# A mixture-of-attention stage reordered: scores, probabilities, gates and the DMA queue's order

**Trace summary.** One profiled execution on the slowest core, in us unless ns is written; L12 is line 12 of the kernel. 1 busy time (PEld: TensorE's weight loads), 2 busy tenths in 40 slices (PEclk: granted clock), 3 DMA queues, 4 the chain that ended last, 5 costly groups with the idle time before them and its releaser, 6 DMA issues.

```text
span 2005.7 us, 40625 instructions
## 1 busy us (share of the span) xinstructions
PE 1869.5 (93%) x15072; PEld 1542.9 (77%) x15072; DVE 1175.1 (59%) x3027; ACT 779.7 (39%) x1697; POOL 344.0 (17%) x342
## 2 busy tenths in 40 slices
PE   6688999999999999999999999999999999999987
PEld 5566878778787877878788787887878787787867
DVE  3637566475656747565574646647565674756544
ACT  2234343344433344344344333434433344434322
POOL 1112021121202112121121202112120211212110
PEclk8579999999999999999999999999999999999988
DMA  3321312323131222312223131232313123230222
GB/s 102 94 72 48 104 32 71 82 80 92 48 95 45 74 82 76 91 44 79 62 80 84 49 102 37 74 82 80 92 46 93 49 74 82 76 95 29 78 51 60
DMA packets 154126, 144.74 MB, mean 72 GB/s; under 512 B 70753, under 2 KB 141802, under 8 KB 149866
## 3 DMA queue, kind: packets, MB, share of 16 engines
q1 hardware_dynamic: 152042, 136.84, 25.2%
q10 hardware_dynamic: 1920, 5.31, 0.8%
HBM read 109.60 MB, written 32.51 MB: 71 GB/s over the span
## 4 chain that ended last, share of the span: by engine, by line
PE 53%; issue 21%; DVE 11%; DMA 4%; POOL 4%; ACT 3%; SPq 2%; DVEq 0%; POOLq 0%; ACTq 0%
PE pa L718 7%; PE pa L734 6%; PE pa L619 4%; PE pa L632 3%; PE pa L519 3%; PE pa L678 2%; PE pa L645 2%; PE p_up L543 2%; SPq L410 2%; PE pa L472 2%; PE pa L507 2%; PE p_acc L557 2%; DMA rel_scratch<-sr 2%; PE p_up L544 2%; PE p_up L545 2%
## 5 line engine op out<-in xcount | busy, mean ns | idle before, releaser
L906 ACT ACTIVATE hid_hi<-gated 128x324 fp32r<-128x324 f32 x256 | 120.3, 470 | 214.9 <-PE p_acc L560 136.3
L557 PE MATMUL p_acc<-hid_hi,w_hi 128*128 128x324 f32 x512 | 193.2, 377 | 4.5 <-DVE hid_lo L1230 3.5
L1104 POOL TENSOR_TENSOR scores_room<-scores_room,s2max 108x486 f32<-108x486 f32 x128 | 128.3, 1002 | 328.9 <-DVE s2max L1319 328.9
L1230 DVE SCALAR_TENSOR_TENSOR hid_lo<-gated,hid_hi 128x324 fp32r<-128x324 f32 x256 | 174.2, 680 | 14.8 <-ACT hid_hi L906 14.8
L793 PE MATMUL pa<-turns,ctxT 128*108 128x256 f32 x768 | 175.2, 381 | 0.5 <-ACT ctxT L1009 0.5
L543 PE MATMUL p_up<-xn_hi,w_hi 128*128 128x324 f32 x512 | 174.4, 341 | 0.0
L1262 DVE SCALAR_TENSOR_TENSOR gated<-p_up,ff_b,gate 128x324 f32<-128x324 f32 x256 | 140.7, 550 | 53.2 <-PE p_up L545 38.8
L734 PE MATMUL pa<-krel,qeT 128*108 128x242 f32 x768 | 163.5, 369 | 0.0
L1370 DVE COPY sr<-pa 108x484 f32<-108x484 f32 x64 | 42.3, 661 | 206.4 <-PE pa L734 206.4
L544 PE MATMUL p_up<-xn_hi,w_lo 128*128 128x324 f32 x512 | 161.4, 315 | 0.0
L545 PE MATMUL p_up<-xn_lo,w_hi 128*128 128x324 f32 x512 | 160.3, 313 | 0.0
(11 more groups left out here) (170 smaller groups left out, 3843.0 us busy)
## 6 DMA issues: line engine op xcount, KB each, us to landing
gate<-gate_scratch SPq DMA_DIRECT2D x224, 162.0 KB, 3.4
rel_scratch<-sr SPq DMA_DIRECT2D x64, 407.5 KB
turns<-moa_qw_in SPq DMA_DIRECT2D x16, 1024.0 KB, 6.8
turns<-moa_ow_in SPq DMA_DIRECT2D x16, 1024.0 KB, 4.9
xT<-x_in SPq DMA_DIRECT2D x16, 588.0 KB, 5.1
turns<-alibi_in SPq DMA_DIRECT2D x16, 410.1 KB
scores_room<-rel_scratch SPq DMA_DIRECT2D x128, 51.3 KB
out<-src ACTq DMA_DIRECT2D x16, 324.0 KB
```

Source lines behind the costliest of these rows:

```text
L557: mm(p_acc[m][:, 0:GT], w2_hi[:, e, cols], hid_hi[:, e % 2, :], start=(e == 0), stop=False)
L1104: nc.gpsimd.tensor_tensor(s1[:, b % 2, c], s1[:, b % 2, c], s1max[:, b % 2, c].unsqueeze(2).broadcast_to((PT, NP, T)), ALU.subtract).then_ ...
L1230: V.scalar_tensor_tensor(hid_lo[:, e % 2, :], gated[:, e % 2, :], 0.0, hid_hi[:, e % 2, :].bitcast(F32), ALU.max, ALU.subtract).then_inc(h ...
```

**Timings so far.**

| what | before |
|---|---|
| median of 3 runs | 2005.21 us (2003.06 to 2005.55) |
| the profiled execution: its own time, its span | 2007.51 us, 2005.7 us |
| TensorE busy | 1869.5 us (93%) |
| VectorE busy | 1175.1 us (59%) |
| ScalarE busy | 779.7 us (39%) |
| GpSimd busy | 344.0 us (17%) |
| mean granted clock of TensorE | 0.965 |

**Task.**

```python
gates = _topk_gates(x @ gate_w, KA)                       # KA = 2 of EA = 8
q = (jnp.einsum('bsd,edh->bseh', x, q_w) + q_b) * HD ** (-0.5)
k = x @ k_w + k_b
v = x @ v_w + v_b
scores = jnp.einsum('bqeh,bkh->beqk', q, k)
rel_s = jnp.einsum('bqeh,rh->beqr', q, rel_table)
scores = scores + jnp.take_along_axis(rel_s, rel_idx[None, None], axis=-1)
p = jax.nn.softmax(scores, axis=-1)
ctx = jnp.einsum('beqk,bkh->bqeh', p, v)
out = jnp.einsum('bqeh,ehd,bqe->bqd', ctx, o_w, gates)
return out + jnp.einsum('bqe,ed->bqd', gates, o_b)
```

**Change tried.** The stores of the relative positions and the loads behind them get another order in the queue; the gates are transposed by TensorE and stored behind the scores of sequence 1; the product with the gates read back goes to another PSUM bank, ahead of the second half of the patches. Fill units move: one more ahead of the attention's projection, one fewer behind it, three between the scores, none directly behind the gate product. VectorE's plain normalisation (`normalise_once`) moves into the gate computation; ScalarE's exponential of a sequence stands behind the copy of the transposed probabilities of the one before it; the output products 0 and 1 stand between the sequences 1, 2 and 3, ahead of `embeddings` and `token_major` of the next group. The memset of the ones stands behind the last normalisation. Cut to its core:

```diff
-GATES_AT = 2
-FILL_LN, FILL_S2 = 7, 4
+FILL_PROJ, FILL_LN = 2, 6
+SR_FILLS = (0, 1, 1, 1)
 # the DMA queue
-                for b in range(NB):
-                    ... store of rel b
-                    if b == 0:
-                        ... store of the gates
-                    else:
-                        rel_back(b - 1)
-                    if b == 1:
-                        ... load of the gates
-                rel_back(NB - 1)
-                fill(FILL_S2 + 2 * NB)
+                fill(SR_FILLS[0])
+                rel_store(0)
+                rel_store(1)
+                ... store of the gates
+                rel_back(0)
+                ... load of the gates
+                fill(SR_FILLS[1])
+                rel_store(2)
+                rel_back(1)
+                fill(SR_FILLS[2])
+                rel_store(3)
+                rel_back(2)
+                fill(SR_FILLS[3])
+                rel_back(3)
+                fill(7)
 # TensorE
-                fill(1)
+                fill(FILL_PROJ)
                 pe.wait_ge(y1_dve.sem, y1_dve.at(g, NB))
-                for b in range(NB):
-                    if b == GATES_AT:
-                        ... transposes of the gates
-                    s2_scores(b)
-                    patches(g + 1)
-                mm(pa[2][0:PT, 0:NB * NP], gate_rows[:, :], ...
-                fill(FILL_S2)
-                for b in range(NB):
-                    fill(1)
-                    p2_transposes(b)
-                    fill(1)
-                    ctx_product(b)
-                    embeddings(g + 1)
-                moa_output(0)
-                    token_major(g + 1)
-                moa_output(1)
-                moa_output(2)
+                fill(SR_FILLS[0])
+                s2_scores(0)
+                fill(SR_FILLS[1])
+                s2_scores(1)
+                gates1_transposed()
+                s2_scores(2)
+                pe.wait_ge(g1T_act.sem, g1T_act.at(g, 1))
+                fill(SR_FILLS[2])
+                s2_scores(3)
+                fill(SR_FILLS[3])
+                    patches(g + 1, (0,))
+                pe.wait_ge(gates_in.sem, gates_in.at(g, 16))
+                mm(pa[3][0:PT, 0:NB * NP], gate_rows[:, :], ...
+                    patches(g + 1, (1,))
+                for b in range(2):
+                    p2_transposes(b)
+                    fill(1)
+                    ctx_product(b, 0)
+                    ctx_product(b, 1)
+                    fill(1)
+                moa_output(0)
+                p2_transposes(2)
+                fill(1)
+                ctx_product(2, 0)
+                half()
+                ctx_product(2, 1)
+                half()
+                p2_transposes(3)
+                moa_output(1)
+                ctx_product(3, 0)
+                half()
+                ctx_product(3, 1)
+                half()
+                    embeddings(g + 1)
+                fill(1)
+                    token_major(g + 1)
+                moa_output(2)
 # ScalarE
-                fill(FILL_S2)
-                for b in range(NB):
-                    if b == 0:
-                        p2_out(b)
-                    if b < NB - 1:
-                        s2_soft(b + 1)
-                    fill(1)
-                    if b:
-                        p2_out(b)
-                    fill(1)
-                    ctx_out(b)
+                for b in range(2):
+                    p2_out(b)
+                    fill(1)
+                    s2_soft(b + 1)
+                    ctx_out(b, 0)
+                    ctx_out(b, 1)
+                    fill(1)
+                s2_soft(3)
+                p2_out(2)
+                fill(1)
+                ctx_out(2, 0)
+                ctx_out(2, 1)
+                fill(1)
+                p2_out(3)
+                ctx_out(3, 0)
+                ctx_out(3, 1)
+                fill(1)
 # GpSimd
-                s2_sum(1)
-                s2_less_max(1)
-                s2_sum(2)
-                for b in range(NB):
-                    if b + 2 < NB:
-                        s2_less_max(b + 2)
-                    if b + 3 < NB:
-                        s2_sum(b + 3)
+                for b in range(1, NB):
+                    s2_sum(b)
+                    s2_less_max(b)
 # VectorE
-                normalise_twice(g, h_res, src, normed, 2, norm_dve, meanwhile=lambda: fill(4))
+                normalise_twice(g, h_res, normed, 2, norm_dve, meanwhile=lambda: fill(4))
+                def once_and_scores():
+                    normalise_once(h_res, src)
+                    s2_out(0)
-                gates_of(T, NB, EA, 1, gates1[:, :, :], gates1_dve, lambda: s2_out(0))
+                gates_of(T, NB, EA, 1, gates1[:, :, :], gates1_dve, once_and_scores)
+                s2_out(1)
+                s2_out(2)
+                fill(SR_FILLS[2])
                 ... positions of sequence 0 added, its maximum taken away
+                s2_out(3)
                 s2_total(0)
+                s2_factor(0)
+                s2_top(1)
+                    hidden(g + 1)
...
-                    ones()
                 normalise(g, moa_x, normed, 4 if do_next else 3, norm_dve, meanwhile=b_end)
+                    ones()
```

More of the change, by code:

```diff
@@ L51 @@
 BIG = 1e30
-FIRST_STEPS, BODY_STEPS = 2, 38
-GATES_AT = 2
-FILL_LN, FILL_S2 = 7, 4
+FIRST_STEPS, BODY_STEPS = 2, 37
+FILL_PROJ, FILL_LN = 2, 6
+SR_FILLS = (0, 1, 1, 1)
 PIECES = [(e, q, (e * T + q) // PT, (e * T + q) % PT, min(T - q, PT - (e * T + q) % PT))
@@ L415, in body, with rel_store @@
                 sp.dma_start(turns[:, :], A["moa_qw"]).then_inc(moa_qw_in.sem, 16)
-                fill(1 + FILL_LN + 1)
+                fill(FILL_PROJ + FILL_LN + 1)
                 sp.wait_ge(qe_ps.sem, qe_ps.at(g, EA))
                 sp.dma_start(turns[:, :], A["moa_ow"]).then_inc(moa_ow_in.sem, 16)
-                for b in range(NB):
+                def rel_store(b):
                     sp.wait_ge(sr_act.sem, sr_act.at(g, 2 * b + 2))
@@ L424, in body @@
                                  sr[:, b, :, T:KW]).then_inc(rel_out[b].sem, 16)
-                    if b == 0:
-                        sp.wait_ge(g1T_act.sem, g1T_act.at(g, 1))
-                        sp.dma_start(gate_dram.ap().rearrange("b e t -> e b t"),
-                                     gates1T.rearrange("e (b t) -> e b t", b=NB)).then_inc(gates_out.sem, 16)
-                    else:
-                        rel_back(b - 1)
-                    if b == 1:
-                        sp.wait_ge(gates_out.sem, gates_out.at(g, 16))
-                        sp.dma_start(gate_rows[:, :], bass.AP(tensor=gate_dram, offset=0,
-                                                              ap=[[PT, NB * NP], [1, PT]])).then_inc(gates_in.sem, 16)
-                rel_back(NB - 1)
-                fill(FILL_S2 + 2 * NB)
+                fill(SR_FILLS[0])
+                rel_store(0)
+                rel_store(1)
+                sp.wait_ge(g1T_act.sem, g1T_act.at(g, 1))
+                sp.dma_start(gate_dram.ap().rearrange("b e t -> e b t"),
+                             gates1T.rearrange("e (b t) -> e b t", b=NB)).then_inc(gates_out.sem, 16)
+                rel_back(0)
+                sp.wait_ge(gates_out.sem, gates_out.at(g, 16))
+                sp.dma_start(gate_rows[:, :], bass.AP(tensor=gate_dram, offset=0,
+                                                      ap=[[PT, NB * NP], [1, PT]])).then_inc(gates_in.sem, 16)
+                fill(SR_FILLS[1])
[7 more added lines that the diff above has]
+                fill(7)
                 if do_next:
@@ L465, in transpose_tiles, with patches @@
                     yield last
-            def patches(g):
+            def patches(g, chunks=range(DC)):
                 pe.wait_ge(x_in.sem, x_in.at(g, 16))
-                for m in range(DC):
+                for m in chunks:
                     for c in range(PC):
@@ L747, in p2_transposes @@
                         last.then_inc(p2T_ps.sem, 1)
-                def ctx_product(b):
-                    for i in range(2):
-                        pe.wait_ge(p2T_act.sem, p2T_act.at(g, 2 * b + i + 1))
-                        if b:
-                            pe.wait_ge(ctx_act.sem, ctx_act.at(g, 2 * (b - 1) + i + 1))
-                        mm(pa[2 + i][:, 0:4 * T], v2[:, b, :], p2T[:, 4 * i * T:4 * (i + 1) * T],
-                           start=True, stop=True).then_inc(ctx_ps.sem, 1)
@@ L768, in body @@
-                if do_next:
-                    pe.wait_ge(sr_act.sem, sr_act.at(g, 2 * NB - 1))
-                    patches(g + 1)
[L771 to L777, removed]
@@ L778, in body, with ctx_product @@
-                fill(FILL_S2)
-                for b in range(NB):
-                    fill(1)
-                    p2_transposes(b)
-                    fill(1)
-                    ctx_product(b)
-                if do_next:
```

(124 more changed lines are left out.)

**After the run.** Change in run time: -1.5%.

The kernel after takes 1974.04 us (median of 4 runs, 1972.15 to 1975.54) against 2004.92 us before: ratio 0.9846, 95% interval 0.9833 to 0.986. That is 30.9 us less.

The account below looks back on a forecast made before the run. TensorE, busy 93% of the span, was taken to bound the kernel. Gains of 8 + 11 + 9 + 9 = 37 us, less 10 us for new waits, made 27 us: 1978 us predicted, range 1948 to 2006.

Parts of the forecast that it names:

- The reordered stage gives back 8 us: Mixture stage: of the 2.0 us a group waited for transposed probabilities, only 0.5 is taken back, 8 us in all.
- The normalisation off the way, 11 us: Plain normalisation, 1.05 us on VectorE, leaves the way to the transposed tokens, where TensorE waited 12.2 us: 11 us.
- One unit more ahead of the projection, 9 us: One more fill unit ahead of the attention's projection covers its wait of 11.0 us: 9 us won.
- The clock, a third of 27 us: Behind the transposed tokens' wait, clock 0.66 for 5 us costs 27 us in all; a third, 9 us, was counted.
- Less 10 us for new waits: Deduction from the summed gains: 10 us for new waits on loads that queue later.
- The strongest way to the other side: Mixture stage without slack waits 0.7 us more per sequence, 42 us; clock drop stays: 2019 us; slower given 0.17.

**Why the prediction was right in the sum and wrong in its parts.**

The main cause of the 30.9 us that the change won is a set of three small moves outside the reordered stage: a normalisation of VectorE taken off the way to the transposed tokens, one unit of filling work put ahead of the projection, and a memset put behind the last normalisation. Done alone on the kernel before, the three gave 1967.80 us against 2007.07 (ratio 0.9788); the reordered mixture stage and DMA queue alone gave 2005.68 us (ratio 0.9997). With the three moves alone TensorE idled 18.4 us less and, at a higher granted clock, was busy 18.9 us less. On top of them the reordering even costs: with it the ratio is 0.9846, and the intervals (0.9756 to 0.982 and 0.9833 to 0.986) do not overlap.

- **The reordered stage gives back 8 us: wrong, it gave nothing.** I forecast that the wait for the transposed probabilities, 2.0 us a group, goes, and that waits for the scaled probabilities take its place, 0.6 us at sequence 0 and 0.7 at sequence 1, because fill units that had covered them stand elsewhere. (That leaves 0.7 us a group, 11 us in all; the 0.5 and 8 that I put down do not follow from these counts. And of the five units only three went to earlier gaps, the other two behind.) The mechanism was the right one; the size of the wait at sequence 1 was off. In the group read of the kernel after, sequence 0 waits 0.33 us, none of it put down to its scaled probabilities, and sequence 1 waits 1.44 us for them. In the whole span 31.7 us went at the context product, and the transposes ahead of it wait 31.7 us for the scaled probabilities, where they had waited 4.3, and 5.8 us for the patches' copies to free their bank. What I missed is that sequence 1 becomes ready 5.7 us behind sequence 0, as it had before (5.5 us): its maximum waits for sequence 0's scaling on VectorE, then GpSimd, ScalarE and VectorE follow one another. Coming to sequence 0 earlier only brings TensorE earlier to that wait. With three fill units put back in front of sequence 0 the wait for the scaled probabilities fell from 31.7 to 17.5 us and the kernel to 1952.56 us (ratio 0.975); that this is better than the three side moves alone is not shown, as the intervals overlap.
- **The normalisation off the way, 11 us: right wait, too small a sum.** The wait for the tokens fell from 12.2 to 0.8 us. Alone the move brought 24.6 us; in its trace TensorE, with the same matmuls, is busy 18.7 us less and idle 8.4 us less. That the wait also costs clock was in another term of the sum.
- **One unit more ahead of the projection, 9 us: right wait, but the gain came another way.** The wait for the attention's output fell from 11.0 to 2.1 us. Alone the unit brought 19.0 us, but hardly by idle time: it also halved the wait for the tokens (12.2 to 6.5 us), while the wait for a fill unit's hidden values (hid_lo) grew by 15.9 us, so that TensorE idled 134.5 us where it had idled 136.2. In that trace, of the slowest of five executions, TensorE is busy 11.2 us less, so the gain is clock. The two moves treat the same spot, so their sum is not their gain together: with the memset they make 39.3 us, where the two alone add up to 43.6, and with the normalisation alone put back into the kernel after, it took 1984.36 us, only some 10 us more.
- **The clock, a third of 27 us: the term was built wrongly and came out too small.** I read one group, 0.66 for 5 us, and took it for all. Windows over the whole span show such a drop in six of the 14 middle groups. On the other side I gave the drop at best an even chance to go, as the narrow gate products stay. They stayed and ran at the full clock; the drop went with the wait. In the middle groups TensorE is busy 10.5 us less, near the 9 us of the term, as these two errors cancel there. And the start and the last group, which the term did not price apart, gave 14.1 us of the span, 11.9 of them in TensorE's busy time. In all TensorE is busy 22.5 us less, two thirds of the 34.4 us between the two profiled executions.
- **The memset of the ones, not in the sum: wrong.** The wait for the last normalisation fell from 11.4 to 2.4 us with everything together. With the plain normalisation alone moved it stayed at 10.1, with the projection's unit alone at 11.4, and with these two and the memset it was 1.9 us, so the memset most likely takes it away; no run moved it alone. The reordered stage without the three moves brought this wait to 5.4 us by itself; why was not tested.
- **Less 10 us for new waits: near in size,** though not on loads: hid_lo (+7.6 us) and the copies of the context (6.7 us). The first is not the reordered stage's: with that alone hid_lo took 2.7 us, with the unit ahead of the projection alone 19.4.

So 27 us were forecast and 30.9 measured because errors cancelled: the clock was worth more than twice what I gave it, the reordered stage nothing. That the sum came so near is luck. The strongest way to the other side was new waits of 0.7 us at each of four sequences, 42 us. Nearly as much came, 37.5 us ahead of the transposes, but mostly as one wait a group, at sequence 1; and it came in place of the 31.7 us that went, with the side moves beside it.

Of the clock the trace shows the two levels and what went before: in the group read of the kernel before, TensorE idled 0.80 us ahead of gate products of 8 columns, and the 5 us from 0.7 us behind their start averaged 0.66 of the full 2.4 GHz. The Trainium skill, "TensorE: Matmul & The Clock Gate", section "What's actually happening", says that the clock is set by how busy the engine has been of late. This case agrees: with the plain normalisation alone moved, the 0.8 us are gone, and none of the 14 middle groups has a drop at these products, where six had one. The new wait can do the same: in the kernel after, the two drops left in the middle groups lie behind waits for the scaled probabilities of 2.10 and 1.72 us, while behind one of 2.07 us the clock stayed at 1.00. The row of TensorE's timeline without a drop, the one of the first drop, and the window at the first drop (5 us at 0.69):

```profile
361.34 0.78 PE L752 MATMUL pa<-ident,sr 108*81 108x108 f32 x6 [2.07 <-DVE sr L1422]
...
1300.43 0.78 PE L752 MATMUL pa<-ident,sr 108*81 108x108 f32 x6 [2.10 <-DVE sr L1422]
```

```profile
1300.00:1305.00 5.00, 4.57 (x20) 3.76 (x21) 3.44 (x8) 2.27 (x5) 2.06 (x2) 0.69 0.33 74
```

What stays open: why the drop follows the same wait in six middle groups and not in the other eight, and how much of the gain at the start of the span belongs to which move. Each count of drops is of one profiled execution; thirteen executions of the kernel before took 1998.19 to 2014.12 us at mean clocks of 0.965 to 0.970, so the counts may differ from one to the next.

**What to carry to other kernels.**

When TensorE is the limit, price a short wait by what the clock does behind it as well as by its own length: here one move that took 11.4 us of a wait away brought 24.6 us. Read the clock in every turn of a loop, not in one. When a wait is covered with filling work, look whether the idle time goes or only moves to the next wait: here 14.6 us went at two waits and 15.9 came at a third. And when a stage's internal order is changed, first compare the spacing at which its inputs become ready with the spacing at which TensorE asks for them: starting the first one earlier won nothing here while the second came 5.7 us later; three fill units put in front of the first took the kernel from 1974.04 to 1952.56 us.

**What the runs showed of the hardware that had not been expected.**

A wait of 0.8 us in front of a run of narrow matmuls was enough for the granted clock to fall to a mean of 0.66 over 5 us, and not in every group: in six of 14 in the kernel before, and again in six of 14 with the reordered stage alone, the other kernel that has this wait. With the wait taken away none of the 14 had a drop there, and none either where one more fill unit ahead of the projection left 0.4 us of it. The wait for the scaled probabilities in the reordered stage, 1.44 us in the group read, was followed by a lower clock in two of 14 groups, where it was 2.10 and 1.72 us, and not in another where it was 2.07 us.
